# Clears, rectifiers, table edges and zero products rearranged in the prologue of a macaron transformer block

## What was changed

The loads of the constants get a semaphore of their own, and the first transposes wait on that alone. VectorE clears the first halves of qh and qq; GpSimd clears v_pad and v_far first, the second half of qh after the first normalisation, and qe, qo and the columns of ones after the second. All eight rectifiers of the first FFN are on ScalarE (four were on VectorE), and so are the four edges of the table tr. The half bias is made on GpSimd. The 20 zero products of the prologue are gone; four stand at the end, between compact(3) and project(3).

```diff
-WARM_START, WARM_NORM, WARM_STACK = 12, (4, 2), 2
+WARM_END = 4
...
-        up_loads = [(cst_sb[:, 0:C_SPREAD], cst[:, 0:C_SPREAD]), (w1_sb[:], w1), (b1_sb[:], b1)]
+        cst_loads = [(cst_sb[:, 0:C_SPREAD], cst[:, 0:C_SPREAD])]
+        up_loads = [(w1_sb[:], w1), (b1_sb[:], b1)]
...
@@ TensorE
             pe.wait_ge(zeros_set, 1)
-            warm(WARM_START, ps_s[:, 0:S])
-            pe.wait_ge(up_loaded, 16 * len(up_loads))
+            pe.wait_ge(cst_loaded, 16)
             for hf in range(2):
                 transpose_half(0, hf)
+            pe.wait_ge(up_loaded, 16 * len(up_loads))
...
-                pe.wait_ge(relu_act, hf + 1)
-                pe.wait_ge(relu_dve, hf + 1)
+                pe.wait_ge(relu_done, hf + 1)
...
-                warm(WARM_NORM[hf], ps_s[:, 2 * S * hf:2 * S * hf + S])
                 transpose_half(1, hf)
...
-            warm(WARM_STACK, ps_s[:, 2 * S:3 * S])
...
             compact(3)
+            warm(WARM_END, ps_r)
             project(3)
@@ ScalarE
             for hf in range(2):
-                act.wait_ge(up_done, 2 * hf + 1)
-                for i in range(2):
+                for i in range(NC):
+                    act.wait_ge(up_done, 2 * hf + i // 2 + 1)
                     ins = act.activation(hT[:, i, HALF_S * hf:HALF_S * (hf + 1)],
                                          ps_s[:, HALF_S * (NC * hf + i):HALF_S * (NC * hf + i + 1)], ACT.Relu,
                                          bias=b1_sb[:, i:i + 1])
-                ins.then_inc(relu_act, 1)
+                ins.then_inc(relu_done, 1)
             act.wait_ge(stk_loaded, 16)
             act.copy(stk_bf[:].rearrange("p n r -> p (n r)"), stk_f).then_inc(stk_cast, 1)
+            act.wait_ge(tr_step, 8)
+            for n in range(2):
+                rows, a, z = slice(HALF * n, HALF * n + HALF), TR0 - REL + n, TR0 + REL + n
+                act.copy(tr[rows, 0:a], tr[rows, a:a + 1].to_broadcast([HALF, a])).then_inc(tr_step, 1)
+                act.copy(tr[rows, z + 1:TRW], tr[rows, z:z + 1].to_broadcast([HALF, TRW - z - 1])).then_inc(tr_step, 1)
@@ VectorE
             dve.memset(zeros[:], 0.0).then_inc(zeros_set, 1)
+            dve.memset(qh[:, 0].rearrange("p h q -> p (h q)").bitcast(F32), 0.0).then_inc(zeroed, 1)
+            dve.memset(qq[:, 0].rearrange("p h q -> p (h q)").bitcast(F32), 0.0).then_inc(zeroed, 1)
             dve.wait_ge(x_loaded, 16)
             moments(0, x_in, range(NC))
             normalise(0, x_in, range(NC))
-            dve.wait_ge(up_loaded, 16 * len(up_loads))
+            dve.wait_ge(cst_loaded, 16)
...
-            dve.wait_ge(down_loaded, 16 * len(down_loads))
-            dve.tensor_scalar(b2_half[:], b2_sb[:], 0.5, None, ALU.mult).then_inc(half_made, 1)
-            relu_half(0)
-            relu_half(1)
-            dve.wait_ge(tr_step, 8)
-            for n in range(2):
-                rows, a, z = slice(HALF * n, HALF * n + HALF), TR0 - REL + n, TR0 + REL + n
-                dve.tensor_copy(tr[rows, 0:a], tr[rows, a:a + 1].to_broadcast([HALF, a])).then_inc(tr_step, 1)
-                dve.tensor_copy(tr[rows, z + 1:TRW],
-                                tr[rows, z:z + 1].to_broadcast([HALF, TRW - z - 1])).then_inc(tr_step, 1)
             first_residual(0)
@@ GpSimd
             pool.memset(minus_half[:], -0.5).then_inc(halves_set, 1)
-            pool.memset(qh[:, 0].rearrange("p h q -> p (h q)").bitcast(F32), 0.0).then_inc(zeroed, 1)
-            pool.memset(qh[:, 1].rearrange("p h q -> p (h q)").bitcast(F32), 0.0).then_inc(zeroed, 1)
-            pool.memset(qq[:, 0].rearrange("p h q -> p (h q)").bitcast(F32), 0.0).then_inc(zeroed, 1)
+            pool.memset(v_pad[:], 0.0).then_inc(ones_set, 1)
+            pool.memset(v_far[:], 0.0).then_inc(ones_set, 1)
             pool.wait_ge(halves_set, 1)
             root(1, 0, NC)
-            pool.memset(v_pad[:], 0.0).then_inc(ones_set, 1)
-            pool.memset(v_far[:], 0.0).then_inc(ones_set, 1)
+            pool.wait_ge(xn_made, NC)
+            pool.memset(qh[:, 1].rearrange("p h q -> p (h q)").bitcast(F32), 0.0).then_inc(zeroed, 1)
+            pool.wait_ge(down_loaded, 16 * len(down_loads))
+            pool.tensor_scalar(b2_half[:], b2_sb[:], 0.5, None, ALU.mult).then_inc(half_made, 1)
+            pool.wait_ge(half_made, 1)
+            pool.wait_ge(x_loaded, 16)
+            pool.tensor_tensor(xb, x_in, b2_half[:].unsqueeze(1).to_broadcast([P, NC, D]),
+                               ALU.add).then_inc(xb_made, 1)
+            for hf in range(2):
+                root(2 + hf, 2 * hf, 2 * hf + 2)
+            pool.wait_ge(xn_made, 2 * NC)
             pool.wait_ge(ones_set, 2)
             for dst in (v_pad, v_far):
...
                     ins = pool.memset(dst[:, :, lo:hi:step, c1:c1 + 1], 1.0)
             ins.then_inc(seats_set, 1)
-            pool.wait_ge(half_made, 1)
-            pool.wait_ge(x_loaded, 16)
-            pool.tensor_tensor(xb, x_in, b2_half[:].unsqueeze(1).to_broadcast([P, NC, D]),
-                               ALU.add).then_inc(xb_made, 1)
-            for hf in range(2):
-                root(2 + hf, 2 * hf, 2 * hf + 2)
             for dst in (qe, qo):
                 pool.memset(dst.rearrange("p i s -> p (i s)").bitcast(F32), 0.0).then_inc(qeo_zeroed, 1)
```

More of the change, by code:

```diff
@@ L228, in post @@
             return ps_x[:, 1536 + P * i:1536 + P * (i + 1)]
-        x_loaded, up_loaded, down_loaded = sem("x_loaded"), sem("up_loaded"), sem("down_loaded")
+        x_loaded, cst_loaded, up_loaded, down_loaded = sem("x_loaded"), sem("cst_loaded"), sem("up_loaded"), sem("down_loaded")
         qkv_loaded, stk_loaded, relk_loaded = sem("qkv_loaded"), sem("stk_loaded"), sem("relk_loaded")
@@ L238, in build @@
         transposed, xnT_made = sem("transposed"), sem("xnT_made")
-        up_done, relu_act, relu_dve, down_done = sem("up_done"), sem("relu_act"), sem("relu_dve"), sem("down_done")
+        up_done, relu_done, down_done = sem("up_done"), sem("relu_done"), sem("down_done")
         half_made, xb_made, x1_made, x1_biased = sem("half_made"), sem("xb_made"), sem("x1_made"), sem("x1_biased")
@@ L338, in _ @@
             sp.dma_start(x_in, x_t).then_inc(x_loaded, 16)
-            for loads, loaded in ((up_loads, up_loaded), (relk_loads, relk_loaded), (down_loads, down_loaded),
+            for loads, loaded in ((cst_loads, cst_loaded), (up_loads, up_loaded), (relk_loads, relk_loaded), (down_loads, down_loaded),
                                   ([(stk_f, stk)], stk_loaded), (qkv_loads, qkv_loaded), (late_loads, late_loaded)):
@@ L955, in lower_part @@
                 lower_count[0] += 1
[L957 to L963, removed]
             def mask(G, parities):
```

## What the kernel has to compute

```python
x = x + 0.5 * ffn(layernorm(x))          # ffn: relu(x W1 + b1) W2 + b2, 128 -> 512 -> 128
x = x + attention(layernorm(x))          # 16 heads of 8
x = x + 0.5 * ffn(layernorm(x))
# attention, with rel_k and rel_v of 257 rows of 8:
idx = clip(key - query, -128, 128) + 128
scores = (q . k + q . rel_k[idx]) / sqrt(8)
w = softmax(scores)
out = (w @ v + sum_k w * rel_v[idx]) @ Wo.T + bo
```

## The kernel as it stood

| | |
|---|---|
| median of 3 runs | 153.55 us (153.05 to 155.04) |
| profiled execution, time | 152.13 us |
| profiled execution, span of the slowest core | 150.3 us |
| busy: PE, DVE, ACT, POOL | 131.5, 123.2, 91.1, 22.8 us |
| chain that ended last: PE, DVE, issue, POOL | 62%, 23%, 6%, 2% of the span |
| mean granted TensorE clock, cores | 0.920 to 0.955 |

### Its profile

The page is one execution under the profiler, slowest core; times in us unless marked ns, Lnnn a source line. Parts: engine busy times, 40 slices in busy tenths (PEclk is TensorE's granted clock), DMA queues, the critical chain, the costliest instruction groups (busy, mean ns, idle before and its releaser), DMA issues.

```text
span 150.3 us, 6474 instructions; the slowest of 8 cores (147.9 to 150.3 us)
## 1 busy us (share of the span) xinstructions
PE 131.5 (87%) x2952; PEld 111.2 (74%) x2952; DVE 123.2 (82%) x209; ACT 91.1 (61%) x119; POOL 22.8 (15%) x40
## 2 busy tenths in 40 slices
PE   6619996396899999999999999999999998997573
PEld 2117973174688999998898889889998897896463
DVE  0498587898965799999979999999999999933731
ACT  3004403488268779999895858858699467840140
POOL 7491216360000000000000000030000052000220
PEclk9975899955579999999999999999999999999999
DMA  4793290099181029004600000000000000000001
GB/s 99 182 274 72 79 340 2 9 293 276 58 182 28 4 60 152 9 4 112 101 4 4 4 4 4 7 4 4 4 17 4 4 4 4 0 22 4 4 0 35
DMA packets 17146, 9.32 MB, mean 62 GB/s; under 512 B 10840, under 2 KB 16608, under 8 KB 16992
## 3 DMA queue, kind: packets, MB, share of 16 engines
q1 hardware_dynamic: 17120, 8.92, 23.9%
HBM read 6.29 MB, written 2.64 MB: 59 GB/s over the span
## 4 chain that ended last, share of the span: by engine, by line
PE 62%; DVE 23%; issue 6%; DMA 2%; ACT 2%; POOL 2%; DVEq 0%; POOLq 0%
PE ps_s L423 12%; PE ps_s L416 9%; PE ps_x L486 6%; PE ps_x L465 5%; PE ps_x L445 5%; PE ps_x L437 4%; DVE k L947 4%; PE ps_s L551 4%; DVE weights L916 3%; PE ps_s L428 3%; DMA weights<-x 2%; PE ps_s L465 2%; PE ps_x L538 2%; ACT weights L734 2%; PE ps_x L513 2%
## 5 line engine op out<-in xcount | busy, mean ns | idle before, releaser
L1011 DVE TENSOR_TENSOR weights<-weights,mb 128x2048 f32<-128x2048 f32 (+1 forms) x17 | 36.8, 2170 | 0.0
L734 ACT COPY weights<-ps_s 128x1024 f32<-128x1024 f32 x32 | 32.0, 1021 | 6.2 <-PE ps_s L423 5.3
L742 ACT ACTIVATE weights<-weights 128x2048 f32<-128x2048 f32 (+1 forms) x17 | 30.7, 1817 | 1.7 <-DVE weights L1011 1.7
L416 PE MATMUL ps_s<-qh,k 128*128 128x64 bf16 x512 | 26.0, 195 | 0.3 <-ACT weights L734 0.2
L423 PE MATMUL ps_s<-qq,tr 128*128 128x32 bf16 x640 | 26.2, 194 | 0.0
L416 PEld LDWEIGHTS ps_s<-qh,k 128*128 128x128 bf16 x512 | 21.4, 99 | 3.4 <-ACT weights L734 1.1
L423 PEld LDWEIGHTS ps_s<-qq,tr 128*128 128x128 bf16 x640 | 22.5, 100 | 0.0
L986 DVE TENSOR_TENSOR mtmp<-weights 128x1024 f32<-128x1024 f32 x15 | 18.2, 1216 | 2.1 <-ACT weights L734 2.0
L1273 POOL TENSOR_TENSOR rstd<-var,minus_half 128x1 f32<-128x1 f32 x4 | 2.2, 554 | 100.2 <-DVE var L1035 100.2
L748 ACT COPY mb<-ps_x 128x512 f32<-128x512 f32 x16 | 9.4, 589 | 9.4 <-PE ps_x L445 9.3
L486 PE MATMUL ps_x<-weights,tv 128*32 128x64 f32 x640 | 12.6, 221 | 0.1
(11 more groups left out here) (134 smaller groups left out, 200.8 us busy)
## 6 DMA issues: line engine op xcount, KB each, us to landing
stack_q<-weights SPq DMA_DIRECT2D x6, 288.0 KB, 3.5
tv<-relv_ext SPq DMA_DIRECT2D x1, 1536.0 KB, 6.4
qq<-stack_q SPq DMA_DIRECT2D x6, 256.0 KB, 4.7
qh<-stack_q SPq DMA_DIRECT2D x6, 128.0 KB, 3.8
stack_q<-weights SPq DMA_DIRECT2D x3, 192.0 KB, 4.1
w_sb<-w SPq DMA_DIRECT2D x2, 256.0 KB, 4.2
weights<-stk SPq DMA_DIRECT2D x1, 512.0 KB, 6.5
cst_sb<-cst SPq DMA_DIRECT2D x1, 352.0 KB, 3.6
```

Of the source, the lines that this page charges most:

```text
L416: pe.matmul(bank[:, 2 * UQ * a:2 * UQ * (a + 1)], k2[:, a, P * c:P * c + P], qh[:, g % 2, 2 * a:2 * a + 2, UQ * j:UQ * j + UQ], start=(a = ...
L734: act.copy(dst, src).then_inc(evacuated, 1)
L742: act.activation(v, v, ACT.Exp, scale=SCALE).then_inc(exped, 1)
L1011: dve.tensor_tensor(v, v, m, ALU.subtract).then_inc(shifted, 1)
```

## Forecast, written ahead of the run

One serial chain up to the first scores (x load, normalisation, two FFN products, second normalisation, VectorE's copies) sets the time; 2.9 + 0.4 + 0.9 - 0.8 = 3.4 us, less about 0.2, gave 150.35 us, range 148.8 to 152.7.

## Timing with the edit

The kernel now needs 2.2% less time.

| | before | after |
|---|---|---|
| median of 10 runs each | 153.08 us | 150.34 us (148.53 to 152.46) |
| ratio, with 95% interval | | 0.978 (0.973 to 0.984) |
| profiled execution, time / span of the slowest core | 152.13 / 150.3 us | 149.46 / 147.7 us |
| busy PE, DVE, ACT, POOL | 131.5, 123.2, 91.1, 22.8 us | 125.7, 121.1, 94.6, 21.9 us |
| mean granted clock, cores | 0.920 to 0.955 | 0.954 to 0.965 |

By the ratio the kernel is 2.2% faster. The ratio compares executions in which no die was held back, the medians are of all ten (150.34 / 153.08 is 0.982).

A forecast was written before the change was run, and what follows sets the result against it.

The forecast's parts named there:

- The first normalisation: VectorE's first four normalise tiles, with GpSimd's long clears moved into the wait for x: 4.11 to about 1.2 us, 2.9 gained.
- Table edges off VectorE: Four table-edge copies, 0.35 us each, delay the first residual; on idle ScalarE they cost nothing, 0.4 us gained.
- All eight rectifiers on ScalarE: First FFN: with all rectifiers on ScalarE, they keep pace with the up products at the low clock.
- The second normalisation: Second normalise of the last two tiles, beside a clear of qe: 1.47 us instead of 0.60, so 0.9 us gained.
- its give-back: Seats, clears and bias now run later, beside VectorE's copies, and take back 0.8 us.
- given back behind the first scores: Clock shifts later in the kernel take about 0.2 us off the 3.4 us sum.
- The clock in the up products: In the up products the clock rises after as much real work as before, three microseconds sooner.
- the zero products as weight that can be left in or out: Prologue: the clock rose late in the up products in spite of twelve zero products; their removal got no term.
- the strongest way to slower: Without zero products, 1.2 GHz through the down products: 3.73 becomes about 7.1 us, later projections add 0.8; 154.5 us total.
- The four zero products at the end: At the kernel's end they fit a gap of about 1.1 us and bring nothing.

## Looking back

### Why the prediction was right in its time and wrong about the zero products

**The main cause.** The kernel went from 153.08 to 150.34 us (medians; ratio 0.978, interval 0.973 to 0.984) because GpSimd's two long clears, 1.80 us each, no longer run beside VectorE's first four normalise tiles. The tiles fell from 4.11 to 1.11 us, and the first up product starts 3.1 us sooner after x has landed. With the changed kernel's clears alone put back in the old order, the tiles took 4.12 us and the kernel 0.995 (0.988 to 1.003) of the time before. The gain had a condition that the prediction did not see: the first twelve zero products had to go too. That is the step that failed, below.

**The time: right, and in its last digits by luck.** The prediction took 3.2 us off 153.55 us and so came to 150.35. The kernel before then had a median of 153.08 us, 0.5 us less, and the medians differ by 2.7 us, 0.5 us less than forecast; the two cancel. By the interval of the ratio the gain is 2.5 to 4.1 us.

**The first normalisation: right.** The prediction took 2.9 us off, from a neighbouring row of the same form without GpSimd beside it (0.30 us a tile). Measured were 3.0 us in the row and 3.1 us to the up products. The tiles in the old order were blocked, not slowed: the first two, begun at 7.00 us, ended at 10.60 us, just behind the second clear (10.46 us), and the last two took 0.5 us more. All four took 1.11 us alone. This is what the Trainium skill states (SBUF — State Buffer, section "Who interferes with whom"): a VectorE operation in a two-port mode, which tensor_scalar can enter, and GpSimd exclude each other for a whole instruction. The trace agrees, and the tiles did not get in between the two clears either. The same clears did not hold up VectorE's memsets in that way: one of 1,024 columns began at 1.29 us, took 0.91 us and was over at 2.20 us, while the clear of v_pad ran to 2.57 us.

**Table edges off VectorE: right.** 0.4 us was predicted. The first residual starts 1.98 us after the down products start, where it was 2.30 us, so 0.3 us. All eight rectifiers on ScalarE kept pace, as forecast: the down products start 0.16 us ahead of the end of the up products in both kernels.

**The second normalisation: right, and its give-back too small.** The 0.9 us came (1.47 to 0.60 us). The prediction let 0.8 us come back in VectorE's copies; the eight copies of q went from 2.41 to 3.67 us, 1.3 us. With the ones and the clears of qe and qo moved into GpSimd's wait for the down products they took 2.27 us, and the first scores came 1.2 us sooner after the landing of x, so the term and its cause are shown. The terms as measured, 3.1 + 0.3 + 0.9 - 1.3 = 3.0 us, where the prediction had 3.4, stand beside 3.2 us from the landing of x to the first scores (36.45 to 33.28 us, mean of eight cores) and 2.9 us from there to the end (145.5 to 142.7 us). So about 0.3 us were given back behind the first scores; the prediction had put 0.2 for this.

**The clock in the up products: right.** The prediction expected the clock to rise as late within the up products as before, three microseconds sooner. The up products took 5.67 us as a mean of eight cores before and 5.50 us after, and start 3.1 us sooner after the landing of x.

**The step that failed: the zero products as weight that can be left in or out.** The sum gave their removal no term, and the strongest way to slower was that without them the clock would stay low through the down products. Nothing of that came: the down products took 3.73 us in both kernels. (That rival's price was also a little short: twice 3.73 is 7.5 us and not 7.1, which would have made its time 154.9 us.) The danger lay on the other side. With the first twelve zero products put back into the changed kernel alone, it took 156.73 us instead of 150.34, and with the later eight put back alone 149.18 us on the same chip. With the clears moved and all else as before, zero products included, it took 159.91 us where the kernel before had 154.38. In all 16 executions of the three kernels that have both the early clears and the twelve products, two or four cores had a mean granted clock of 0.79 to 0.81, with spans 7 to 12 us longer than the median of the other cores. In the three that were profiled it was 0.81 from 12 to 14 us on and, apart from stretches at 0.50, to the end. In the 20 executions with early clears and without the twelve (12 of the changed kernel, four each of two variants) no core did. In the old order of the clears it came in some executions only: 5 of 34 with the zero products, and 2 of 10 with none in the prologue. So the twelve are enough together with the early clears, but the fall does not need them.

The traces show the sequence. Before, TensorE idled from 6.2 to 10.7 us; the granted clock, 1.00 up to about 9 us, fell in this gap, and the up products began at the low clock (0.50). With the clears moved, the transposes follow the zero products after 0.3 to 2.2 us, and the up products run at the high clock, in 3.69 to 3.72 us, on seven, five and six of the eight cores of the three profiled executions. A few microseconds later some of these cores are held at 0.81: all ten cores that fell were among the 18 that had run their up products at the high clock, and none of the other six fell. On the cores that escaped, the zero products did shorten the way: their spans are 142.4 to 144.8 us in the profiled execution with the twelve alone put back, against 144.6 to 147.7 us in the changed kernel. But the slowest core sets the time. The Trainium skill (TensorE: Matmul & The Clock Gate, section "Seeing it yourself", its note on the peak-current limiter) describes a third level of 13/16, which is 0.81, that a whole die takes once three of its cores run dense matmuls. The level agrees with these runs. For the extent the measurement decides: in 15 of the 16 executions only pairs of neighbouring cores of a die fell (as 0 and 1, 6 and 7), and the rest of the die kept 0.93 to 0.97; in one all four cores of a die fell.

Whether it is the early high clock of many cores at once or the total load of the first 12 us that brings the clock down was not separated: both come with the twelve products. The runs show only that with the early clears the twelve suffice and the later eight do not. No trace was kept of an execution that fell in the old order of the clears, so the cause of the fall stays open.

**The four zero products at the end: right on cost, and not quite without effect.** The prediction said that they fit a gap and bring nothing. They cost nothing: they ended at 138.88 us, VectorE's result was ready at 138.89 us, and the product that needs it began at 138.94 us.

```profile
137.85 1.03 PE L394 MATMUL ps_x<-zeros 128*128 128x512 bf16 x4
...
138.60 0.29 DVE L1017 TENSOR_TENSOR attT<-ps_s,rden 128x128 f32<-128x128 f32 x1
...
138.94 0.49 PE L520 MATMUL ps_s<-wo_sb,attT 128*128 128x128 f32 x2
```

But the traces hold an effect. Where these four are absent, the clock fell to 0.50 ahead of the last steps on 9 of 24 cores (two in the kernel before, three with the clears alone moved, four in the changed kernel with all former zero products and none at the end); where they are present, on none of 40. From the start of VectorE's last row like the one at 138.60 to the end it is 9.0 us on a core that kept its clock and 11.2 us on core 1 of the last of these kernels. Of these two stretches of that kernel the first is core 1 and the second is core 0, where nothing fell; the third number from the end is the granted clock:

```profile
138.00:141.00 3.00, 2.65 (x11) 2.25 (x12) 0.81 (x4) 0.77 (x4) 1.00 (x2) 0.50 0.00 0
...
138.00:141.00 3.00, 2.14 (x16) 1.69 (x15) 1.05 (x3) 1.82 (x7) 0.71 (x2) 1.00 0.00 0
```

In the kernel before it was 9.0 us on the slowest core and 9.6 us on the two that fell, so little of the measured gain comes from here. No run has these four alone, so their worth is not shown.

### What to carry to other kernels

Look for GpSimd instructions whose start lies just ahead of a VectorE group on the critical path and whose mean is some times that of the same form elsewhere; move them into a wait of both engines, and check what they then run beside, since part of the gain can come back there. When a change closes a gap behind zero products, read the granted clock of every core: here the cores that kept their clock came out sooner, and the fall of two or four others to 0.81 cost more than that. A change of several parts may work only as a whole; here neither the clears alone (159.91 us) nor the rest without them (0.995) brought anything.

### What the runs showed of the hardware

- A granted clock of 0.81 came over cores in neighbouring pairs (0 and 1, 2 and 3, 4 and 5, 6 and 7), from 12 to 14 us on in the three profiled executions that have it, and lasted to the end apart from stretches at 0.50. It cost a core 7 to 12 us of about 146 in the 16 executions of the kernels with early clears and the twelve zero products.
- The clock column shows 1.00 from the start of a trace until the first recorded change. On the slowest core of the kernel before, the twelve zero products of 512 columns took 5.0 us, 0.42 us each, where four later ones took 1.03 us, 0.26 us each, under the same 1.00. Durations are the safer reading in the first microseconds.
- When the first products quicken differs from core to core: the twelve zero products took 4.36 to 5.30 us in the kernel before and 4.07 to 5.30 us with the first twelve put back into the changed kernel. There the core with 4.07 us waited 2.17 us for its transposes and was the only one whose up products took 4.70 us; after gaps of 0.28 to 1.46 us they took 3.69 us.
- In the changed kernel the clock falls to 0.50 at some point after 24 us. Between 33 and 36 us it was back at 0.74 to 0.79, as a mean of the stretch, on cores 2, 3 and 6 and still 0.50 on the other five, which had it back only between 39 and 42 us. Those three reach their first scores 1.2 to 2.2 us sooner after the landing of x, a spread nearly as large as the whole change.
